# Transposed pass in the orientation of the others, groups of eight blocks, out-degrees summed from loaded units, and small VectorE steps set between the one-hots

**Profiler page.** The page is one execution under the profiler, slowest core; times in us unless marked ns, Lnnn a source line. Parts: engine busy times, 40 slices in busy tenths (PEclk is TensorE's granted clock), DMA queues, the critical chain, the costliest instruction groups (busy, mean ns, idle before and its releaser), DMA issues.

```text
span 2425.8 us, 58263 instructions
## 1 busy us (share of the span) xinstructions
PE 2056.0 (85%) x19090; PEld 1734.6 (72%) x19090; DVE 1587.7 (65%) x4597; ACT 1035.3 (43%) x2106; POOL 1060.5 (44%) x946
## 2 busy tenths in 40 slices
PE   1049778999999777899998887989999999999898
PEld 1048767888888777888888787885555555899555
DVE  6688899888888899988888888731123310143323
ACT  0036676666666677666666575640111100010111
POOL 4646777666666777766666666500000000000011
PEclk9996888666666899766668686669999999999999
DMA  4423444333333334333334242329888798877785
GB/s 115 113 47 117 127 122 135 111 111 112 112 111 110 116 114 133 113 112 112 111 112 137 87 136 87 92 85 337 271 271 271 247 306 287 272 240 212 249 282 150
DMA packets 235424, 387.22 MB, mean 160 GB/s; under 512 B 63091, under 2 KB 172170, under 8 KB 228585
## 3 DMA queue, kind: packets, MB, share of 16 engines
q1 hardware_dynamic: 202918, 352.42, 44.9%
q0 software_dynamic: 32448, 34.04, 6.9%
HBM read 299.84 MB, written 86.43 MB: 159 GB/s over the span
## 4 chain that ended last, share of the span: by engine, by line
PE 63%; DVE 19%; issue 8%; ACT 4%; DMA 2%; POOL 2%; DVEq 1%; SPq 0%; ACTq 0%; POOLq 0%
PE PS L1602 22%; PE PS L1461 14%; PE PS L1452 6%; PE PS L1473 6%; PE PS L1439 6%; PE PS L1442 4%; DVE OHW L652 3%; PE PS L1599 3%; DVE KWH L636 3%; DVE KOH L626 2%; DVE LOH L626 2%; PE PS L1547 2%; ACT pairs L1281 1%; DVE ea L589 1%; POOL G L896 1%
## 5 line engine op out<-in xcount | busy, mean ns | idle before, releaser
L896 POOL DMA_INDIRECT G<-y_dram,srcc x850 | 949.9, 1118 | 446.8 <-issue 280.2
L1252 ACT ACTIVATE pairs<-PS 128x500 fp8e4<-128x500 f32 (+1 forms) x650 | 396.6, 619 | 490.0 <-PE PS L1442 247.6
L1602 PE MATMUL PS<-ring,XB 125*128 125x500 fp8e4 (+1 forms) x2600 | 558.6, 370 | 2.3 <-DMA ring<-at_dram 2.3
L1439 PE MATMUL PS<-KOH,LOH 128*128 128x100 f16 x3125 | 443.7, 246 | 119.5 <-DVE KWH L636 71.9
L1461 PE MATMUL PS<-Y,W 125*125 125x64 f32 x2500 | 475.6, 363 | 0.0
L1461 PEld LDWEIGHTS PS<-Y,W 125*125 125x125 f32 x2500 | 455.0, 279 | 0.0
L1602 PEld LDWEIGHTS PS<-ring,XB 125*128 125x128 f16 x2600 | 255.9, 99 | 257.2 <-issue 9.3
L1439 PEld LDWEIGHTS PS<-KOH,LOH 128*128 128x128 f16 x3125 | 325.5, 128 | 146.1 <-issue 83.8
L984 POOL DMA_DIRECT2D out<-OUTS x12 | 15.9, 1324 | 833.0 <-DVE OUTS L851 778.2
L1281 ACT ACTIVATE pairs<-PS 125x1024 fp8e4<-125x1024 f32 (+1 forms) x350 | 327.1, 935 | 38.9 <-PE PS L1452 38.0
L1452 PE MATMUL PS<-ident_b,pairs 128*128 128x128 bf16 x2500 | 259.6, 261 | 96.1 <-ACT pairs L1281 93.6
(11 more groups left out here) (215 smaller groups left out, 1608.4 us busy)
## 6 DMA issues: line engine op xcount, KB each, us to landing
ring<-at_dram SPq DMA_DIRECT2D x240, 640.0 KB, 4.7
ea<-edge_attr SPq DMA_DIRECT2D x52, 1088.0 KB
at_dram<-pairs SPq DMA_DIRECT2D x50, 800.0 KB
a_dram<-pairs SPq DMA_DIRECT2D x50, 768.0 KB
ring<-a_dram SPq DMA_DIRECT2D x60, 640.0 KB, 4.4
G<-y_dram,srcc POOLq DMA_INDIRECT x850
ring<-at_dram SPq DMA_DIRECT2D x20, 320.0 KB, 2.9
a_dram<-pairs SPq DMA_DIRECT2D x50, 32.0 KB
```

The lines of the kernel that those rows point to most:

```text
L896: e.indirect_dma_start(out=to, out_offset=None, in_=table, in_offset=bass.IndirectOffsetOnAxis(ap=index, axis=axis)).then_inc(s, 16)
L1252: e.activation(to, frm, ACT.Copy, scale=CSC, saturate=False).then_inc(cnt_out, 1)
L1439: ins = e.matmul(PS[:, g % 2, at], LOH[:, t, :], KOH[:, t, :], start=True, stop=True)
L1602: ins = e.matmul(sums, XB[:, PLANE[p], h, 0:P], at_unit[0:BN, s, 0:n, k, 0:BN], start=h == 0, stop=h == NB - 1)
```

**Timings so far.**

- median of three runs: 2421.02 us (2409.02 to 2427.04)
- profiled execution, its own time: 2427.41 us
- span of its profile: 2425.8 us
- PE busy: 2056.0 us, 85%
- PE weight load busy: 1734.6 us, 72%
- DVE (VectorE) busy: 1587.7 us, 65%
- ACT (ScalarE) busy: 1035.3 us, 43%
- POOL (GpSimd) busy: 1060.5 us, 44%
- PE in the chain that ended last: 63%
- DVE in that chain: 19%

**Reference program.**

```python
x = layernorm(x + segment_sum(sigmoid(edge_attr @ ps_w.T) * (x * cj)[src], dst) * ci)
h = relu(mean_agg(x[src], dst) @ W1_l.T + b1 + x @ W1_r.T)
x = layernorm(x + mean_agg(h[src], dst) @ W2_l.T + b2 + h @ W2_r.T)
agg_in  = mean_agg(x[src], dst)
agg_out = mean_agg(x[dst], src)          # divided by max(out-degree, 1)
x = layernorm(x + x @ W_self + b_self + 0.5 * (agg_in @ W_s2d + b_s2d) + 0.5 * (agg_out @ W_d2s + b_d2s))
x = layernorm(x + ((segment_sum(x[src], dst) + (1 + eps) * x) @ W1 + b1) @ W2 + b2)
```

**Modification.** Pass 3 takes the same form as the others: the node rows are held still and the turned copy of the counts streams, so its sums come out in the same orientation, and the division by the out-degree moves behind the product with the weights. The out-degrees, which the 129th column gave, are now summed from the units of the untransposed copy while these lie in the ring in passes 0 to 2: GpSimd adds fifths 0, 2 and 4 (one in each pass), ScalarE sums fifths 1 and 3 with its accumulator (in passes 0 and 1), and VectorE reduces the partial sums before pass 3. A group is eight destination blocks, as two units of four for each fifth of the sources; the ten buffers of the ring now hold one group, and a buffer is loaded again when TensorE, and the engine that counts from it, have read it. In the build, the chains of small VectorE operations (keys, row statistics, row normalization), which stood in one piece with a wait after each step, are cut into single steps placed after one-hots of different positions, and the two products of the weighted one-hots are one instruction.

The diff, cut to its core:

```diff
...
 RING = 5
-QG = 4
+QG = 8
...
-UC = QG * HC * PITCH // 2
+NU = NB // UQ + 1
+UC = UQ * HC * PITCH // 2
...
-TRO = {0: 0, 2: 1, 4: 2, 6: 3, 8: 4, 9: 5, 10: 6}
-TRE = {13: 0, 15: 1, 17: 2, 19: 3, 21: 4, 22: 5, 23: 6}
+TRO = {0: 0, 2: 1, 4: 2, 6: 3, 8: 4, 10: 5, 11: 6}
+TRE = {13: 0, 15: 1, 17: 2, 19: 3, 21: 4, 23: 5, 24: 6}
 OHAT = {4: 0, 6: 1, 8: 2, 10: 3, 13: 4}
+ROWSAT = ((5, 6, 7, 13, 14, 15, 16), (16, 17, 18, 21, 22, 23, 24))
...
+            def key_steps(k, g):
+                if g == 12:
+                    e.wait_ge(ks_in, 16 * (k + 1))
+                    step(e.tensor_copy(KF[:, 0, :], KS[:, :]), False)
+                elif g == 13:
+                    e.wait_ge(dve_step, key_at[0])
+                    step(e.tensor_scalar(KF[:, 1, :], KF[:, 0, :], 1.0 / BN, 0.5 / BN - 0.5, ALU.mult, ALU.add), False)
+                elif g == 14:
+                    e.wait_ge(dve_step, key_at[0])
+                    step(e.tensor_scalar(KF[:, 1, :], KF[:, 1, :], MAGIC, None, ALU.add), False)
...
+                elif g == 19:
+                    e.wait_ge(dve_step, key_at[0])
+                    e.sem_inc(key_made, 1)
+                key_at[0] = st.now
+            key_at = [0]
...
...
-                x3r(e.scalar_tensor_tensor(row[:, D:2 * D], at(XS, j), XSC, row[:, 0:D], ALU.mult, ALU.subtract))
+                if n == 0:
+                    if b == 0:
+                        e.wait_ge(ow_used, LR * (i + 1))
+                    else:
+                        e.wait_ge(odd_done, i + 1)
+                    (evr, odr)[b](e.scalar_tensor_tensor(Z[:, b, :], acc, ci[:, bass.ds(j, 1)], at(XS, j), ALU.mult, ALU.add))
+                elif n == 1:
+                    e.wait_ge((even_taken, odd_taken)[b], (evr, odr)[b].now)
+                    step(e.bn_stats(lnst[:, b, :], Z[:, b, :]), False)
+                    row_at[b] = st.now
+                elif n == 2:
+                    e.wait_ge(dve_step, row_at[b])
+                    settled(e)
+                    mvr(e.bn_aggr(lnmv[:, b, :], lnst[:, b, :]))
...
-                for c in range(2):
-                    w = ph[:, c, t0 - FT:t1 - FT, :].unsqueeze(2).to_broadcast(full)
-                    ins = e.tensor_tensor(KWH[:, c, s0:s0 + t1 - t0, :].rearrange("p t (c s) -> p t c s", s=2), hot, w, ALU.mult)
-                return ins
+                n = t1 - t0
+                hot = KOH[:, s0:s0 + n, :].unsqueeze(2).to_broadcast([P, n, 2, K2])
+                w = ph[:, t0 - FT:t1 - FT, :, :].rearrange("p t a s -> p (t a) s").unsqueeze(2).to_broadcast([P, 2 * n, K2 // 2, 2])
+                return e.tensor_tensor(KWH[:, s0:s0 + n, :, :], hot, w, ALU.mult)
...
                         dot_of(1, i + 1)
-                    if g == 5 and not first:
-                        rows_stats(i - 1, 0)
+                    if g in ROWSAT[0] and not first:
+                        rows_steps(i - 1, 0, ROWSAT[0].index(g))
+                    if g in ROWSAT[1] and not first:
+                        rows_steps(i - 1, 1, ROWSAT[1].index(g))
                     if g == 8:
                         planes()
                     if g in OHAT:
                         if OHAT[g] == 0:
                             e.wait_ge(sig_ready, 2 * i + 2)
                         weights_of_edges(i, OHAT[g])
-                    if g == 11 and not first:
-                        rows_done(i - 1, 0)
-                    if g == 15 and not last:
-                        make_keys(i + 1)
-                    if g == 16 and not first:
-                        rows_stats(i - 1, 1)
+                    if not last:
+                        key_steps(i + 1, g)
                     if g == 20 and not last:
                         dot_of(0, i + 1)
-                    if g == 22 and not first:
-                        rows_done(i - 1, 1)
...
-            def sums_in(g, n, par):
-                S = group_sums(par)[0:BN, 0:n, :]
-                e.wait_ge(unit_used, CH * (NGA * 3 + g + 1))
-                settled(e)
-                step(e.tensor_scalar(AC[:, 0, 0:n], S[:, :, 2 * D], 1.0 / CSC, 1.0, ALU.mult, ALU.max))
-                step(e.tensor_scalar(AC[:, 0, 0:n], AC[:, 0, 0:n], XSC * CSC, None, ALU.mult))
-                step(e.reciprocal(AC[:, 1, 0:n], AC[:, 0, 0:n]))
-                inv = AC[:, 1, 0:n].unsqueeze(2).to_broadcast([BN, n, D])
-                step(e.tensor_tensor(AL[:, 0:n, :], S[:, :, D:2 * D], inv, ALU.mult), False)
-                step(e.tensor_tensor(MO[:, 0:n, :], S[:, :, 0:D], inv, ALU.mult))
-                mark(mor, e.tensor_tensor(MO[:, 0:n, :], MO[:, 0:n, :], AL[:, 0:n, :], ALU.add))
...
+            def out_degrees():
+                e.wait_ge(red_pool, 3 * NGA)
+                e.wait_ge(red_act, 2 * NGA)
+                done = Steps(0)
+                e.tensor_reduce(RO[:, :], od_sum[:, :, :], AX, ALU.add).then_inc(od_step, 1)
+                e.wait_ge(od_step, done.mark())
+                for k, c in enumerate((1, 3)):
+                    e.tensor_reduce(RO[:, HC * c:HC * (c + 1)], od_act[:, 0:NU, HC * k:HC * (k + 1)].rearrange("p u h -> p h u"),
+                                    AX, ALU.add).then_inc(od_step, 1)
+                    e.wait_ge(od_step, done.mark())
+                e.tensor_scalar(RO[:, :], RO[:, :], 1.0 / CSC, 1.0, ALU.mult, ALU.max).then_inc(od_step, 1)
+                e.wait_ge(od_step, done.mark())
+                e.reciprocal(RO[:, :], RO[:, :]).then_inc(od_step, 1)
+                e.wait_ge(od_step, done.mark())
...
+            def out_counts(p, c, g, n, first):
+                for u, m in halves_of(n):
+                    s = 2 * c + u
+                    e.wait_ge(unit_in[s], 16 * ((NGA * p + g if u == 0 else NGF * p + g) + 1))
+                    settled(e)
+                    got = at_unit[0:BN, s, :, :, 0:BN]
+                    to = od_sum[:, HC * c:HC * (c + 1), :]
+                    if m == UQ:
+                        e.tensor_tensor(od_two[:, :, :, :], got[:, 0:2], got[:, 2:4], ALU.add).then_inc(pool_step, 1)
+                    else:
+                        e.tensor_copy(od_two[:, :, :, :], got[:, 0:2]).then_inc(pool_step, 1)
+                    e.wait_ge(pool_step, pool.mark())
+                    settled(e)
+                    e.tensor_tensor(od_one[:, :, :], od_two[:, 0, :, :], od_two[:, 1, :, :], ALU.add).then_inc(pool_step, 1)
+                    e.wait_ge(pool_step, pool.mark())
+                    settled(e)
+                    if first and u == 0:
+                        e.tensor_copy(to, od_one[:, :, :]).then_inc(pool_step, 1)
+                    else:
+                        e.tensor_tensor(to, to, od_one[:, :, :], ALU.add).then_inc(pool_step, 1)
+                    e.wait_ge(pool_step, pool.mark())
+                    settled(e)
+                e.sem_inc(red_pool, 1)
...
+                    e.wait_ge(at_stored[b], 16 * TURNS)
+                e.wait_ge(tr_ready, 2 * NTB * TURNS)
+                e.memset(od_sum[:, :, :], 0.0).then_inc(pool_step, 1)
+                e.wait_ge(pool_step, pool.mark())
+                for p, c in ((0, 0), (1, 2), (2, 4)):
+                    out_counts(p, c, 0, QG, True)
+                    with e.Fori(0, NGF - 1) as i:
+                        pool.enter(i, 6)
+                        out_counts(p, c, i + 1, QG, False)
+                        pool.leave(NGF - 1)
...
+            def load_unit(p, g, n, c):
...
+                        if not isinstance(g, int):
+                            frm = frm.rearrange("a p j n -> (a p) j n")
+                    else:
+                        to = ring[:, s, 0:m * (UC // UQ)].rearrange("p (q n) -> p q n", q=m)
+                        frm = at_dram[c, :, bass.ds(QG * g + UQ * u, m), :]
+                    e.dma_start(to, frm).then_inc(unit_in[s], 16)
+            def load_group(p, g, n):
+                before = p - 1 if isinstance(g, int) and g == 0 else p
                 for c in range(CH):
-                    e.wait_ge(unit_used, CH * (NGA * p + g - 2) + c + 1)
-                    load_unit(p, g, n, c, par)
+                    e.wait_ge(unit_used, CH * (NGA * p + g - 1) + c + 1)
+                    settled(e)
+                    if (before, c) in READER:
+                        e.wait_ge(READER[before, c], NGA * p + g)
+                        settled(e)
+                    load_unit(p, g, n, c)
...
+            def out_counts(p, c, g, n, act):
+                k = (1, 3).index(c)
+                for u, m in halves_of(n):
+                    s = 2 * c + u
+                    e.wait_ge(unit_in[s], 16 * ((NGA * p + g if u == 0 else NGF * p + g) + 1))
+                    settled(e)
+                    for h in range(HC):
+                        ins = e.activation(spare[:, h, 0:m, :], at_unit[0:BN, s, 0:m, h, 0:BN], ACT.Copy, saturate=False, accum_out=od_c[:, u, h:h + 1])
+                    ins.then_inc(act_step, 1)
+                    e.wait_ge(act_step, act.mark())
```

(147 more changed lines are left out.)

205 lines of the change are left out of this document (103 added, 102 removed).

**Predicted.** VectorE was taken to set the build's pace, with GpSimd's gathers capping the gain. From 2421 us: -60 build, -23 transposed pass, +45 ScalarE's counts, +25 GpSimd's adds, giving 2408 us, range 2325 to 2475.

**After the run.** New time over old: 1.0532, so slower.

The changed kernel takes 2547.91 us (2545.47 to 2549.6, four runs) beside 2424.03 us for the kernel before on the same chip: a ratio of 1.0532, 95% interval 1.0481 to 1.0583. It is slower by about 5%.

A forecast was written before the change was run, and what follows sets the result against it.

The forecast's parts named there:

- GpSimd as a cap on the rate only: Build: 36 gathers a turn need about 52 us, capping the 4 us saving at 2.4 us for 25 turns, -60 us.
- that what VectorE saves is gained: Build: spread key and row chains and merged products save VectorE 4 us a turn; 2.4 us counted for 25 turns, -60 us.
- VectorE sets the pace: Build: a turn of two blocks takes 54.5 us, with hardly a gap on VectorE.
- ScalarE in pass 1: Pass 1: twenty counts, 13 us or more, start after the square root; TensorE's own terms wait about 7 us a group, +45 us.
- GpSimd's sums: Passes 0 and 2: adding 10,000 elements a group takes 11 us hidden, or 22 us costing +50 us; +25 us counted.
- Adds that are far slower: Counting passes: GpSimd adds far slower than half VectorE's pace, all three stretch, ending at 2480 us; no separate chance given.
- The transposed pass: Pass 3: takes 173 us, about 150 in the other orientation with own terms, -23 us.

**Why the prediction was wrong.**

The forecast was 2408 us, with the build faster by 60 us; the kernel took 2548 us, beside 2424 us before. Two causes make nearly all of the loss. In the build the first read of the keys was moved ahead of the time at which they land (the first product of the passes comes 55 us later, where 60 us earlier were forecast), and in pass 1 ScalarE's counts stand ahead of a copy that TensorE waits for (54.6 us longer). With the key steps put back in one piece and the later of ScalarE's two counts moved to the next pass, the kernel took 2451.7 us, 96 us less.

- **The step that failed: GpSimd as a cap on the rate only.** The forecast counted 36 gathers a turn at about 52 us, under the 54.5 us of a turn, took what was left as the gain, and took where the key steps stand as free. By its own rows a gather takes 1.47 us with its gap (76 of them 111.9 us, without 4.7 us of waiting for TensorE), so 36 take 53 us, and 1.5 us a turn was the most to gain, 38 us in all and not 60. More than that, the gathers lie in a loop. TensorE frees the first rows of the next turn at position 12; GpSimd then issues 34 row gathers, 50 us, before the gather of keys, which takes another 3.4 us to land, and any delay at the start of the loop comes on top, so of a turn of 54.5 us nothing is left to give. In one turn of the changed kernel TensorE freed the rows 10.8 us after VectorE's read, and the next read came 53.4 us behind that: the turn took 64.2 us. The old chain read the keys behind position 15, the new first step reads them behind position 12. VectorE then waited 243.8 us for keys in 23 turns, 20.1 us in the trace before. With the key chain alone put back in one piece behind position 15, the kernel took 2506.8 us instead of 2548. With the single steps kept, but three positions later, it took 2551.5 us: the wait for the gather fell to 58.8 us, but the turned and copied keys came late at the start of the next turn, 94.2 us in all. And the kernel before, with nothing changed but its chain moved from position 15 to 12, waited 175.5 us for the keys and took 2484 to 2489 us, where it took 2452 us unmoved in the same comparison.
- **A second step that failed: that what VectorE saves is gained.** The saving was sized about right: its busy time per turn fell from about 52.5 to 49 us, where 4 us were forecast. But "VectorE sets the pace" was read from one stretch of turns of 54.5 us and multiplied by 25. In 14 of 24 turns of the trace before the granted clock was 0.63 to 0.71, a turn lasted 58.5 to 61.7 us, and in the slowest of them TensorE was busy for 56 and VectorE waited for it; there a faster VectorE waits longer. With the key chain back in one piece, and the rest of the build as changed, the turns from the third on were 58.7 to 60.8 us and all 24 summed to 1420.6 us, against 1406.1 us in the trace before. The 60 us are not there; whether the spread row steps and the merged products gain or lose a little cannot be told, as the executions of the kernel before differ by more among themselves (2381 to 2464 us).
- **The clock.** From 190 to 1600 us the granted clock was 0.67 in the changed kernel and 0.72 in the trace before, which has five turns at 0.87 or more behind its first; the changed kernel has none, nor has the kernel before with its chain moved. But the kernel before also ran at a lower clock, and 25 us longer, in the comparison with that run, so the traces do not show that the late keys alone lower the clock. That they cost time is shown apart from it: with the chain back in one piece 41 us came back, at a granted clock of 0.68. Why a turn recovers the higher clock or not is open.
- **ScalarE in pass 1 was right in mechanism and 10 us too small.** The forecast had the count start 11 us into a group behind the root of the layer norm, take 13 us, and hold up TensorE's own terms by about 7 us: 45 us. The trace has 11.07 us of waiting, counts 0.60 us apart, and own terms late by 5.6 to 8.1 us in each full group from the second on, 39.9 us in the whole pass; pass 1 grew by 54.6 us. Left out of the forecast was that TensorE runs at a lower clock behind such a wait: its eight products of own terms took 2.04 us there and 1.04 us in pass 0. With that count moved to pass 2, where ScalarE has nothing else to hold up, pass 1 fell from 205.9 to 159.3 us and the kernel to 2492.7 us.
- **GpSimd's sums were right in total, not in place.** The forecast put them between 11 us and 22 us a group and counted 25 us over passes 0 and 2. In the group measured they took 20.2 us, with the load 24.7 us against TensorE's 24.25. With the two other causes mended, leaving the adds out made passes 0 and 2 12.4 us shorter in the traces, pass 1 2.7 us, and the way into pass 3 with that pass 12.0 us; the time fell by 17 us. That the total comes near 25 is in part luck. Adds that are far slower, named as the strongest way to a longer time, are not what happened.
- **The transposed pass was right in direction.** 23 us were forecast; passes 3 and 4 together are 8.1 us shorter, and pass 3 from its first product to its last went from 170.4 to 156.4 us. At the change to pass 3 TensorE now waits 9.7 us for loads behind GpSimd's backlog: its count of the last full group ends at 2213.9 us, and TensorE goes on at 2217.2. With GpSimd's adds left out, and the two other causes mended, passes 3 and 4 took 311.0 us, 19.2 us less than before, so most of the gain is there and that backlog takes back more than half of it.

With the key chain in one piece and the count moved, both together, the kernel took 2451.7 us beside 2415 us for the kernel before in the same comparison: the two gains of 41 and 55 us add, and what the change gains in pass 3 does not outweigh the rest.

**What to carry to other kernels.**

When a step is moved within a loop, ask not only what it costs at its new place but when its operand arrives there: follow the producer back through its queue, one turn around, and add the latency of the landing. A step may stand late in a loop because its data come late. Before a saving is multiplied by the number of turns, look at several turns: one window showed VectorE without a gap, while in more than half of the turns TensorE ran at a lower clock and VectorE waited for it. And an engine that falls behind in one stage can be paid for in the next: GpSimd's counts of pass 2 cost most where pass 3 waits for its first loads.

**What the runs showed of the hardware.**

A busy TensorE can run for long at the lower clock. The stretches below are of one turn of the changed kernel (columns as above). TensorE is busy 1.08 and then 1.72 of 3 us, and in the second of these the granted clock falls from 1.00 to 0.50. It stays there up to 1143 us, though from 1113 us on TensorE is busy for the whole of every stretch; more than half of its products there are f32 ones with 64 columns (0.42 us each). It rises between 1143 and 1146 us, where 4 of 37 products are f32, and is at 1.00 in the last stretch, where 14 of 50 are. What raised it, these rows do not show.

```profile
1101.00:1104.00 3.00, 1.08 (x19) 0.78 (x16) 2.04 (x7) 2.97 (x7) 2.39 (x3) 1.00 0.49 192
1104.00:1107.00 3.00, 1.72 (x17) 1.35 (x17) 2.77 (x7) 3.00 (x8) 2.39 (x3) 0.58 0.17 31
1125.00:1128.00 3.00, 3.00 (x21) 3.00 (x19) 1.23 (x4) 2.17 (x3) 2.39 (x3) 0.50 0.61 248
1140.00:1143.00 3.00, 3.00 (x22) 3.00 (x20) 3.00 (x11) 0.95 (x3) 0.00 (x0) 0.50 1.02 292
1143.00:1146.00 3.00, 3.00 (x37) 3.00 (x37) 3.00 (x11) 0.84 (x2) 1.40 (x1) 0.59 0.72 246
1146.00:1149.00 3.00, 3.00 (x50) 3.00 (x47) 3.00 (x10) 2.62 (x6) 2.39 (x3) 1.00 0.16 25
```

The Trainium skill ("TensorE: Matmul & The Clock Gate", Part 1) states two levels, 1.2 and 2.4 GHz; the rows agree, with 0.50 and 1.00 and values between them only where a stretch holds a change.

GpSimd's two-input adds took 1.8 to 2.0 ns an element (2.27 and 2.55 us for 1250, 4.65 us for 2500), and ScalarE's counts of 500 fp8 elements followed each other every 0.60 us, the read of the accumulator included.
